# A graph attention layer: another order of ScalarE's work in the node phase and in the edge phase

## The diff under test

In the node phase ScalarE rectifies the second half of a block's rows (calls 2 and 3) one step later, directly behind the roots, where before it closed the step; the copies of chunks 2 and 3 out of PSUM are made by VectorE, behind the bias of the next block. In the edge phase the second side's rectified rows (the targets) close the step, where before they stood ahead of the roots, and the exponentials come ahead of the copy of the turned targets.

```diff
--- before.py
+++ after.py
@@ -829,24 +829,21 @@
 
             for i in range(-2, NB):
                 nodes_roots(i)
-                relus_next = i + 2 < NB
-                if relus_next:
+                if -1 <= i < NB - 1:
+                    nodes_relu(i + 1, 2)
+                    nodes_relu(i + 1, 3)
+                if i + 2 < NB:
                     nodes_relu(i + 2, 0)
                 if i >= 0:
                     turned_chunk(i, 0)
                     turned_chunk(i, 1)
-                if relus_next:
+                if i + 2 < NB:
                     nodes_relu(i + 2, 1)
                 if i >= 0:
                     gelu(i, 0)
-                    turned_chunk(i, 2)
                     gelu(i, 1)
-                    turned_chunk(i, 3)
                     gelu(i, 2)
                     gelu(i, 3)
-                if relus_next:
-                    nodes_relu(i + 2, 2)
-                    nodes_relu(i + 2, 3)
 
             def turned_ends(b, h):
                 act.wait_ge(dst_T, 2 * b + h + 1)
@@ -918,22 +915,22 @@
                     relus(s + 3, 1 - par, 0)
                 if whole or 0 <= s < B:
                     turned_sums(s)
-                if whole or s + 3 < B:
-                    relus(s + 3, 1 - par, 1)
                 if whole or s > -3:
                     roots(s, par, whole)
                     if nxt:
                         for h in range(2):
                             turned_ends(b, h)
+                if whole or 0 <= s + 1 < B:
+                    exps(s + 1)
                 if whole or s >= 1:
                     turned(s - 1)
-                if whole or 0 <= s + 1 < B:
-                    exps(s + 1)
                 if nxt and (whole or s > -3):
                     for h in range(2):
                         queries(b, h)
                 if whole or s >= 1:
                     mlp(s - 1)
+                if whole or s + 3 < B:
+                    relus(s + 3, 1 - par, 1)
 
             step(-3, 1, whole=False)
             for s in range(-2, 2):
@@ -1089,6 +1086,12 @@
                                       wide(drs[d % 2][:, NT + 8 * c:NT + 8 * c + 8], C), ALU.mult)\
                        .then_inc(z2_ready[c], 1)
 
+            def nodes_turned(d, c):
+                dve.wait_ge(z_T[c], d + 1)
+                if d:
+                    dve.wait_ge(hid_mm[c], d)
+                dve.tensor_copy(z2T[:, c, :], tp[c % 2][:, :]).then_inc(z_ev[c], 1)
+
             def nodes_out(d):
                 for c in range(NCH):
                     dve.wait_ge(mlp_mm[c], d + 1)
@@ -1101,6 +1104,10 @@
             for i in range(-2, NB):
                 if i >= 0:
                     nodes_bias(i)
+                if i >= 1:
+                    nodes_turned(i - 1, 2)
+                    nodes_turned(i - 1, 3)
+                if i >= 0:
                     nodes_second(i)
                 if i + 2 < NB:
                     nodes_statistics(i + 2)
@@ -1328,6 +1335,8 @@
 
             dve.memset(running[1][:, :, ET - 1:ET], 0.0).then_inc(scanned, 1)
             step(-3, 1, nx=1, whole=False)
+            nodes_turned(NB - 1, 2)
+            nodes_turned(NB - 1, 3)
             nodes_out(NB - 1)
             for s in range(-2, 2):
                 step(s, s % 2, (s + 2) // 2 + 1, (s + 3) // 2 + 1, whole=False)
```

## What the kernel has to compute

```python
h = maximum(layernorm(x), 0)                       # node rows
hn = layernorm(h) * ln1_g + ln1_b
q, k, v = hn @ Wq + bq, hn @ Wk + bk, hn @ Wv + bv # 2 heads of 64
e = edge_attr @ We
alpha = sum(q[dst] * (k[src] + e), -1) / 8
a = segment_softmax(alpha, dst)
agg = segment_sum(a * (v[src] + e), dst)
out = agg @ Wp + bp + h
o = gelu((layernorm(out) * ln2_g + ln2_b) @ W1 + b1) @ W2 + b2
result = x + o + out
```

## Where the time went without the edit

| | before |
|---|---|
| median time | 1732.11 us (1728.81 to 1732.56) |
| profiled execution, own time | 1727.94 us |
| span of the profile | 1726.2 us |
| TensorE matmul busy | 71% |
| VectorE busy | 72% |
| ScalarE busy | 70% |
| GpSimd busy | 73% |
| chain of waits: PE, ACT, DVE, issue | 36%, 30%, 23%, 7% |

### Profiler output for the unedited kernel

One profiled execution on the slowest core, in us unless ns is written; L12 is line 12 of the kernel. 1 busy time (PEld: TensorE's weight loads), 2 busy tenths in 40 slices (PEclk: granted clock), 3 DMA queues, 4 the chain that ended last, 5 costly groups with the idle time before them and its releaser, 6 DMA issues.

```text
span 1726.2 us, 26136 instructions
## 1 busy us (share of the span) xinstructions
PE 1221.0 (71%) x6932; PEld 971.9 (56%) x6932; DVE 1249.9 (72%) x3986; ACT 1210.6 (70%) x2805; POOL 1266.2 (73%) x1287
## 2 busy tenths in 40 slices
PE   0177666677766676888787878787787777877851
PEld 0044444444444455777676767676676666766740
DVE  2566665666666546788888888888888888888853
ACT  0477887777788756677777777777777777777640
POOL 4777777777777777777777776777777778754464
PEclk9987878888888788788989898988989988888985
DMA  2535555544555434444444444344333333333221
GB/s 56 124 102 145 148 146 148 143 123 138 138 148 147 139 106 122 115 132 140 127 127 128 128 134 147 123 132 128 118 120 117 116 121 117 120 122 108 72 95 29
DMA packets 105173, 210.94 MB, mean 122 GB/s; under 512 B 29226, under 2 KB 41487, under 8 KB 101987
## 3 DMA queue, kind: packets, MB, share of 16 engines
q1 hardware_dynamic: 56296, 136.41, 25.4%
q0 software_dynamic: 48816, 73.87, 16.4%
HBM read 110.55 MB, written 103.51 MB: 124 GB/s over the span
## 4 chain that ended last, share of the span: by engine, by line
PE 36%; ACT 30%; DVE 23%; issue 7%; SPq 2%; DMA 1%; POOL 1%; DVEq 1%; ACTq 0%; POOLq 0%
PE tp L583 14%; ACT DO L807 8%; DVE rec L1266 7%; ACT aug_d L879 5%; DVE xst L1119 4%; ACT L863 3%; ACT L887 3%; PE hid_ps L599 3%; DVE hid L1246 3%; PE k_ps L599 3%; PE v_ps L607 2%; PE res_ps L607 2%; PE tp L724 2%; ACT L816 2%; ACT z2eT L899 2%
## 5 line engine op out<-in xcount | busy, mean ns | idle before, releaser
L524 POOL DMA_INDIRECT out<-G,scati x392 | 424.8, 1084 | 121.7 <-issue 118.4
L485 POOL DMA_INDIRECT G<-in_x,srci x392 | 387.6, 989 | 138.1 <-issue 119.1
L485 POOL DMA_INDIRECT G<-in_x,dstg x392 | 392.5, 1001 | 119.5 <-issue 119.5
L807 ACT ACTIVATE DO<-DX,dnm,drs 128x64 f32<-128x64 f32 x800 | 272.4, 428 | 21.3 <-DVE dnm L1082 21.3
L583 PE MATMUL tp<-ident,z 128*128 128x128 f32 x400 | 81.8, 358 | 198.4 <-DVE z L1088 198.4
L583 PEld LDWEIGHTS tp<-ident,z 128*128 128x128 f32 x400 | 67.9, 191 | 239.0 <-DVE z L1088 173.1
L583 PE MATMUL tp<-ident,aug_d 128*65 128x128 f32 x392 | 91.4, 376 | 78.6 <-ACT aug_d L887 78.4
L724 PE MATMUL tp<-ident,rec 128*128 128x128 f32 x196 | 39.7, 333 | 121.6 <-DVE rec L1266 121.6
L734 PEld LDWEIGHTS res_ps<-wp,DO 128*128 128x128 f32 x784 | 114.9, 230 | 17.4 <-ACT DO L909 14.9
L734 PE MATMUL res_ps<-wp,DO 128*128 128x64 f32 x784 | 118.4, 316 | 0.9
L1266 DVE TENSOR_TENSOR_SCAN rec<-factors,hid 128x1024 f32<-128x1024 f32 x49 | 112.4, 2295 | 7.2 <-DVE hid L1258 1.8
(11 more groups left out here) (279 smaller groups left out, 3361.9 us busy)
## 6 DMA issues: line engine op xcount, KB each, us to landing
states<-rec SPq DMA_DIRECT2D x49, 528.0 KB
ends<-G POOLq DMA_DIRECT2D x49, 512.0 KB
X<-ends SPq DMA_DIRECT2D x49, 512.0 KB
DX<-in_x SPq DMA_DIRECT2D x48, 512.0 KB, 7.0
out<-OUTS SPq DMA_DIRECT2D x96, 256.0 KB
XD<-ends SPq DMA_DIRECT2D x49, 256.0 KB, 2.7
edge_rows<-OUTE SPq DMA_DIRECT2D x49, 256.0 KB
G<-edge_rows POOLq DMA_DIRECT2D x49, 256.0 KB
```

What stands on the lines that cost most here:

```text
L485: pool.indirect_dma_start(G[g][:, t, :], None, x, bass.IndirectOffsetOnAxis(ap=table[:, j:j + 1], axis=0))\
L524: pool.indirect_dma_start(out, bass.IndirectOffsetOnAxis(ap=scati[:, j:j + 1], axis=0), G[g][:, t, :], None, bounds_check=last_row, oob_is ...
L807: ins = act.activation(DO[d % DR][:, t, :], DX[d % DR][:, t, :], ACT.Relu, bias=dnm[par][:, t:t + 1], scale=drs[par][:, t:t + 1])
```

## On the chip

Change in run time: +0.66%.

| | before | changed |
|---|---|---|
| median time | 1730.74 us (5 runs) | 1741.93 us (5 runs) |
| ratio to before, 95% interval | | 1.0066 (1.0050 to 1.0083) |
| span of the profile | 1726.2 us | 1738.7 us |
| mean granted clock of TensorE | 0.85 | 0.83 |

A forecast was written before the change was run, and what follows sets the result against it. Loops of hand-offs between ScalarE, VectorE and TensorE were taken to bound both phases: 1732 - 19 (node phase) + 69 (edge phase) = 1782 us, 8 times in 10 between 1748 and 1808, with 0.88 for slower by over 0.2%.

The forecast's parts named there:

- Both phases are bound by loops of hand-offs, not by a full engine: Node and edge phase: the length of each loop between ScalarE, VectorE and TensorE sets the time, not one full engine.
- Node phase: 16 rectified rows fill a wait, -0.8 us a step, -19 us in all: Node phase, 25 steps: 16 late rows move into the stretch from root's end to copies' end; about -0.8 us each, -19 us.
- 9.1 - 4.57 - 5.39: Node loop: new root-to-copies stretch 9.1 us, less its old 4.57 us and the 5.39 us of rows formerly before the root.
- The two copies on VectorE arrive in time: Node phase: VectorE's two copies arrive before TensorE, busy in between, asks for them.
- Edge phase: the loop grows by 1.8 - 0.4 = 1.4 us, +69 us in all: Edge phase, 49 steps: carry and scan 1.8 us later, edge-column multiplication gains 0.38 us from the earlier root; +69 us.
- The single buffer of the negative means carries the delay to the scan: Edge phase: next means wait until the late rows, 2.01 us behind the GELU, are read; carry and scan follow 1.8 us later.
- The rows could fit into a wait and the exponential come 1.1 us earlier, with about 1659 us: Edge-phase rival: scan not delayed, 49 x 1.1 us and the 19 us come off; chance of over 0.2% faster 0.09.
- GpSimd's transfers have slack in the tail: Tail: GpSimd's row transfers have slack, so they neither help nor hinder.
- The price of an exponential ahead of a copy: Edge phase: the turned targets' copy waits for a 1.28 us table load and the exponential; GELU about 0.9 us later.

## Looking back

### Why the prediction was right in direction and wrong in size

The main cause of the measured outcome: in the edge phase the late rectified rows, 2.0 us, stand on ScalarE between the GELU and the spread of the coefficients that VectorE's scan reads, and delay the scan by 1.9 us a step and lengthen the step by 1.45 us (21.34 against 19.89 us with the rows put back). With these rows alone put back the kernel took 1684.62 us, 0.9744 of before, while the whole change takes 1.0066: the rows cost 3.2%, about 56 us, more than everything else in the change gains.

The forecast was 1782 us, 50 us more than before, and the kernel took 1741.93 us, 11 us more than the 1730.74 of before. Of the 40 us between forecast and measurement, 32.6 lie in the edge phase (+36.4 us from its first to its last scan, where +69 was forecast) and 10 in the node phase (-29.1 where -19 was forecast). The stretches between the phases and behind the last scan, which the forecast left out, took 5.2 us the other way. The small rest is that the forecast started from 1732 us and not 1730.74, and that these stretches are of the profiled executions and not of the medians.

- *Both phases are bound by loops of hand-offs, not by a full engine.* Right for the two kernels compared. The changed kernel is slower with ScalarE less busy (68% against 70%), and each phase's time followed its loop. The Trainium skill, in "Perfetto Trace Analysis", section "Identifying the Most-Contended Engine", would have the engine with the highest occupancy optimized first; here GpSimd, the highest before at 73%, did not bound the kernel. It did bound the quickest variant: with two buffers for the means and the rows behind the next spread, GpSimd and issue make up 94% of the chain that ended last.
- *Node phase: 16 rectified rows fill a wait, -0.8 us a step, -19 us in all.* Right in mechanism, too small in size. The forecast's own terms, 9.1 - 4.57 - 5.39, make -0.86, and 25 steps of that -21 us, not -19. The last root came 29.1 us earlier, and with the node phase's part of the change alone the kernel took 1696.97 against 1729.03 us, 32 us less. In one step of each kernel, the stretch from the root's end to the end of the two copies grew by 8.91 - 4.57 = 4.34 us and the rest of the loop shrank by 5.60, which makes -1.26. The forecast had 4.5 and 5.39. The rest of the loop lost more than the 5.39 us of rows, because the last GELU now ends 10.28 us after the copies (324.33 after 314.05) and before 10.59.
- *The two copies on VectorE arrive in time.* Right: VectorE waited for TensorE's transposes at these copies (152.9 us in all), and in the same two steps the GELUs came no later after the first copies than before.
- *Edge phase: the loop grows by 1.8 - 0.4 = 1.4 us, +69 us in all.* These are the terms that were mis-sized, and they make most of the error. The step grew from 20.53 to 21.34 us, by 0.8; between the first and last scan it is 36.4 us over 48 steps. The price of the late rows and the moved exponentials was 1.45 us (the scan starts 13.93 us after the multiplication by the edge column, before 12.48), not 1.8: the GELU came 0.6 us later, not 0.9 (11.00 against 10.41), and the rows begin 0.1 us before the GELU's recorded end (1012.00 against 1012.11). The gain was 0.65 (8.06 to 7.41 from the scan to the next multiplication), not 0.4: I read the multiplication's wait for the root from one step that showed 0.38 us, while over 44 steps it is 25.0 us, 0.57 on average, and up to 1.2. It has two sizes. In the 31 steps whose 16 projection matmuls took 2.00 us it is 0.37 us on average, in the 12 where they took over 3 us it is 1.05; the step that I read is of the first kind.
- *The single buffer of the negative means carries the delay to the scan.* Wrong as the cause; this is the step of the mechanism that failed. With two buffers the means started at 10.82 and no longer at 12.93, and the scan at 13.89, with one buffer at 13.93; the kernel took 1737.38 us. ScalarE takes its instructions in order, and the spread stood behind the rows just as the means did. In one step of the changed kernel the carry, which follows the means, ended at 1014.79 and the spread at 1014.85. Of two waits that end together I named one, and the trace alone could not tell them apart. That the price worked out for the means came near the price of the spread is luck: both stand behind the same 2.0 us.
- *The rows could fit into a wait and the exponential come 1.1 us earlier, with about 1659 us.* This did not happen in the change as made, where the exponential ended 0.6 us earlier (5.81 against 6.39). The rows do fit when there are two buffers for the means and the rows stand behind the spread, where ScalarE runs them while VectorE scans: the step falls to 18.79 us, and the exponential ends at 5.16. The time was 1687.71 us even so.
- *GpSimd's transfers have slack in the tail.* Right for the change (the tail behind the last scan is 70.7 us, before 69.2), and wrong as soon as the edge phase is quicker: with the rows put back (19.9 us a step) the tail is 90.8 us, with the rows behind the spread (18.8) it is 132.5, and most of the gain goes there (in the latter the first to the last scan take 897.0 us, 75.8 less than before, and the tail takes 63.3 more). That is why the shortest step, 18.79 us, gives no better time (1687.71 us) than 19.89 us does (1684.62; the 90.8 us are of an execution that took 1692.91).

The price of an exponential ahead of a copy was read from the table load's own row, 1.28 us, after which the exponential began 1.29 us behind the load's start. The Trainium skill, in "ScalarE: Activation LUTs", section "What ACT_TABLE_LOAD costs", states about 1283 ns for the load, which the trace confirms, and a further 1380 ns of drain for each switch. The trace differs there: the copy before the load ended at 1005.10, the load ran from 1005.11, the exponential from 1006.40, and each of the 201 loads of this trace took 1283 ns and began less than 20 ns after the instruction before it. The measurement decides.

### What to carry to other kernels

When work is moved on an in-order engine "to where it waits", look at what stands behind its new place, not only at what it uncovers: 2 us of work in front of the one instruction that feeds the longest chain delayed it by 1.9 us a step, and the same work directly behind it, with a second buffer for what it reads, did not delay it at all. When two waits end at nearly the same moment, removing one alone may move nothing, as here; price both. And take a wait's size from its sum over the phase, not from one step.

### What the runs showed of the hardware

TensorE's granted clock was lower in the changed edge phase (0.82 between 700 and 1600 us, before 0.87), where it waited longer for the scan. The stretches are TensorE's wait for the scan, the transposes of its result (changed only), and the projection with what follows (columns: busy us of PE, PEld, DVE, ACT, POOL, then granted clock, DMA share, GB/s). Before:

```profile
1012.70:1015.10 2.40, 0.00 (x0) 0.00 (x0) 2.33 (x2) 1.24 (x6) 2.10 (x2) 1.00 0.51 132
...
1016.60:1018.60 2.00, 1.98 (x16) 1.84 (x16) 1.87 (x5) 2.00 (x9) 1.40 (x2) 1.00 0.17 26
```

Changed:

```profile
1013.70:1017.40 3.70, 0.42 (x4) 0.23 (x3) 3.12 (x6) 3.05 (x11) 3.09 (x3) 1.00 0.57 172
1017.40:1019.10 1.70, 1.63 (x10) 1.38 (x10) 1.59 (x9) 0.78 (x2) 1.40 (x2) 0.74 0.84 236
1019.10:1022.60 3.50, 3.50 (x18) 3.50 (x18) 3.47 (x8) 2.21 (x6) 2.58 (x4) 0.50 0.55 185
```

Before, TensorE waited 2.54 us and the 16 projection matmuls ran at a granted clock of 1.00, the level of 2.4 GHz, in 2.00 us. In the changed kernel it waited 3.35 us, the clock fell during the transposes to 0.50, the level of 1.2 GHz, and the matmuls took 3.52 us. The Trainium skill, in "TensorE: Matmul & The Clock Gate", section "What's actually happening", describes a clock with two levels that is set by how busy the engine has been recently; the granted clock of these rows agrees with the two levels, and what set it was not isolated by a run. Over all edge steps the 16 matmuls take 3.46 us on average, against 2.44 before and 2.10 with the rows put back. The length of that one wait does not settle the clock alone: with the rows behind the spread TensorE waited only 1.45 us in one step, and its projection took 3.51 us there too.

The lower clock does not explain what the late rows cost. Steps with TensorE at full clock can be compared across kernels (the first 10 us of one in the changed kernel, then of one with the rows put back):

```profile
811.44:821.44 10.00, 8.94 (x64) 7.28 (x62) 9.09 (x36) 7.36 (x12) 7.87 (x8) 1.00 0.24 64
```

```profile
919.78:929.78 10.00, 9.47 (x65) 7.61 (x66) 9.26 (x37) 7.65 (x14) 7.55 (x10) 1.00 0.53 157
```

Between 700 and 1600 us the changed kernel has 3 steps like this and the kernel with the rows put back has 5. In all of them the GELU ends 9.95 to 9.98 us into the step. The scan then starts at 12.89 us in the changed kernel and at 11.00 with the rows put back, and the step takes 20.32 and 18.86 us. So at the same clock the late rows still delay the scan by 1.9 us and lengthen the step by 1.46. The other steps of both kernels have a stretch of lower clock ahead of the GELU, and against the full-clock steps the mean start of the scan is 1.04 us later in both (13.93 and 12.04): the lower clock costs about 1 us a step in each, and cancels from their difference.
